# The threshold search of an expert gate: 15 rounds of 3 float32 compares become 8 rounds of up to 15 compares on 16-bit halves

**Trace summary.** How to read it: one execution, slowest core, us unless ns; L and a number is a source line. 1 busy time by engine, 2 the same in 40 slices (tenths; PEclk the granted TensorE clock), 3 DMA queues, 4 the chain that set the end, 5 groups by cost and what they waited for, 6 DMA issues and landing times. The chain is left out here.

```text
span 2571.4 us, 62026 instructions
## 1 busy us (share of the span) xinstructions
PE 2117.6 (82%) x23018; PEld 1733.0 (67%) x23018; DVE 1326.0 (52%) x3195; ACT 859.8 (33%) x2076; POOL 957.0 (37%) x1373
## 2 busy tenths in 40 slices
PE   4699999995336799999968999999999943268993
PEld 3588888884124699999967888888888821035662
DVE  5377777775679222222214666565656654044444
ACT  0134444332127222222313444444444410013552
POOL 5133333331000577777742222222222213711444
PEclk8799999997655799999988999999999976578996
DMA  8200000102040677666630111111111141201335
GB/s 163 61 23 24 24 24 25 28 23 79 3 137 0 158 174 179 169 174 180 171 79 26 32 31 31 29 30 30 31 31 31 31 120 43 74 16 50 100 99 219
DMA packets 125684, 189.92 MB, mean 74 GB/s; under 512 B 20014, under 2 KB 104348, under 8 KB 124893
## 3 DMA queue, kind: packets, MB, share of 16 engines
q0 software_dynamic: 40512, 100.93, 15.8%
q1 hardware_dynamic: 83550, 86.98, 11.6%
q10 hardware_dynamic: 1536, 0.89, 0.1%
HBM read 137.55 MB, written 60.12 MB: 77 GB/s over the span
## 5 line engine op out<-in xcount | busy, mean ns | idle before, releaser
L1973 PE MATMUL s_p_h<-s_xt,s_w 96*128 96x256 f32 x1152 | 301.7, 384 | 2.6 <-DMA s_w<-in_f_w,s_at 2.6
L941 ACT ACTIVATE a_ex<-a_p_s,a_ntop 128x164 f32<-128x164 f32 (+1 forms) x512 | 168.6, 396 | 372.4 <-DVE a_ntop L864 372.4
L864 DVE TENSOR_REDUCE a_ntop<-a_p_s 128x3 f32<-128x492 f32 x192 | 116.5, 607 | 260.9 <-PE a_p_s L1033 204.3
L1950 ACT ACTIVATE s_hid<-s_p_h,s_w 128x256 f32<-128x256 f32 x288 | 135.9, 474 | 335.3 <-PE s_p_h L1973 275.1
L1984 PE MATMUL s_p_y<-s_w,s_hid 128*128 128x192 f32 x1152 | 238.9, 329 | 6.8 <-ACT s_hid L1950 3.9
L1973 PEld LDWEIGHTS s_p_h<-s_xt,s_w 96*128 96x128 f32 x1152 | 211.8, 193 | 19.9 <-issue 3.0
L1984 PEld LDWEIGHTS s_p_y<-s_w,s_hid 128*128 128x128 f32 x1152 | 204.6, 191 | 26.7 <-ACT s_hid L1950 7.1
L347 DVE TENSOR_TENSOR a_outer<-a_p_e,a_v0x 128x984 f32<-128x984 f32 x128 | 151.4, 1182 | 89.1 <-ACT a_v0x L432 52.9
L1023 PE MATMUL a_p_s<-a_qk,a_qh_a 128*32 128x164 f32 x2688 | 181.0, 308 | 0.0
L1023 PE MATMUL a_p_s<-a_qk,a_qh_b 128*32 128x164 f32 x1344 | 179.7, 306 | 0.0
L1886 POOL DMA_INDIRECT h<-s_y,s_at x96 | 152.8, 1592 | 35.5 <-issue 34.9
(11 more groups left out here) (327 smaller groups left out, 4745.2 us busy)
## 6 DMA issues: line engine op xcount, KB each, us to landing
slots<-in_a_pad SPq DMA_DIRECT2D x32, 272.8 KB, 3.1
s_x<-slots SPq DMA_DIRECT2D x45, 194.0 KB
a_hb<-h SPq DMA_DIRECT2D x128, 63.0 KB
a_hres<-h SPq DMA_DIRECT2D x128, 63.0 KB
s_back<-picked SPq DMA_DIRECT2D x12, 576.0 KB, 8.0
f_h<-h SPq DMA_DIRECT2D x8, 768.0 KB
rows<-f_rows SPq DMA_DIRECT2D x1, 4100.0 KB
h<-a_hnew SPq DMA_DIRECT2D x64, 63.0 KB
```

The costliest lines, as they stand in the source:

```text
L864: nc.vector.tensor_reduce(ntop[0:rows, QG * k:QG * k + n], p_s[0:rows, k % 2, 0:n * T].rearrange("p (i t) -> p i t", i=n), AX, ALU.max, ne ...
L941: a = nc.scalar.activation(ex[k % 3][0:rows, sl, :], p_s[0:rows, k % 2, sl * T:(sl + 1) * T], ACT.Exp, bias=ntop[0:rows, at:at + 1])
L1950: nc.scalar.activation(hid[k % NR][:], p_h[:, k % 2, 0:PC], ACT.Gelu_apprx_tanh, bias=w2[s][:, B1 + k:B1 + k + 1]).then_inc(gelu_done, 1)
L1973: mm = nc.tensor.matmul(p_h[:, k % 2, 0:PC], w1[s][:, g * H0 + k * 128:g * H0 + (k + 1) * 128], xt[s % 2][:, g, :], start=(g == 0), stop=( ...
```

**Old kernel.**

| | before |
|---|---|
| median of 3 runs | 2575.37 us (2565.25 to 2577.56) |
| profiled execution, time | 2573.15 us |
| profiled execution, span | 2571.4 us |
| TensorE matmul busy | 2117.6 us (82%) |
| VectorE busy | 1326.0 us (52%) |
| the 45 counted compares | 671.2 us (first start) to 720.4 us (last start) |
| granted TensorE clock, 671 to 722.8 us | 0.50 |

**Task.**

```python
def _L0_ffn_ref(x, gate_weight, w1, b1, w2, b2):
    ...
    k = S * CAPACITY
    logits = xf @ gate_weight.T
    scores = jax.nn.softmax(logits, axis=-1).T
    vals, idx = jax.lax.top_k(scores.reshape(-1), k)
    gate = jnp.zeros((E * S,), dtype=x.dtype).at[idx].add(vals).reshape(E, S)
    h = jax.nn.gelu(jnp.einsum('sd,edh->esh', xf, w1) + b1[:, None, :], approximate=True)
    out = jnp.einsum('esh,ehd->esd', h, w2) + b2[:, None, :]
    y = jnp.einsum('es,esd->sd', gate, out)
    return y.reshape(Bb, s, d)
```

**Change tried.** The 32 bits of each score are split into a high and a low 16-bit half. Four rounds search the high half (steps 2^10, 2^6, 2^3 and 1, with 15, 15, 7 and 7 candidates), four the low half (steps 2^12, 2^8, 2^4 and 1, with 15 candidates each). Candidates are float32 numbers, and the compares read and write 16-bit tiles. A round's decision is the number of candidates with enough scores, an accumulated output. Before the first round of the low half the scores whose high half is above the one found are counted, the low halves of those whose high half is not equal to it are set to zero, and the number needed is lowered by the count. The rounds are written out instead of looped. The table of candidates that is loaded is smaller, and there are three loads instead of four.

```diff
@@ constants of the file @@
+U16 = mybir.dt.uint16
@@ build_gate0 @@
-        NP = 15
+        passes = [(0, 2 ** b, 2 ** w - 1) for b, w in ((10, 4), (6, 4), (3, 3), (0, 3))]
+        passes += [(1, 2 ** b, 15) for b in (12, 8, 4, 0)]
         logits, gate = t["logits"], t["gate"]
...
+        high = sb("high", [128, E0 * NTILE], U16)
+        low = sb("low", [128, E0 * NTILE], U16)
+        low_kept = sb("low_kept", [128, E0 * NTILE], U16)
+        tested = [sb(f"tested{v}", [128, E0 * NTILE], U16) for v in range(16)]
         ties = sb("ties", [128, E0, NTILE])
         tie_rank = sb("tie_rank", [128, E0 * NTILE])
         before = sb("before", [128, E0 * NTILE])
         room = sb("room", [128, 1])
-        count = sb("count", [128, 3])
-        bits = sb("bits", [128, 3 * NP], I32)
-        bits_f = sb("bits_f", [128, 3 * NP])
-        fits = sb("fits", [128, 3])
+        count = sb("count", [128, 16])
+        grid = sb("grid", [128, 15])
+        fits = sb("fits", [128, 15])
+        passed = sb("passed", [128, 1])
+        half = [sb(f"half{v}", [128, 1]) for v in range(2)]
+        tried = sb("tried", [128, 15])
+        needed = sb("needed", [128, 1])
         found = sb("found", [128, 1], I32)
-        tried = sb("tried", [128, 3], I32)
-        kept = sb("kept", [128, 1], I32)
...
-            dve.wait_ge(loaded, 64)
+            dve.wait_ge(loaded, 48)
             at = expert_softmax(nc, dve, vec, 0, exp_done, logits, shifted, stat, E0)
             nc.vector.tensor_copy(score[:], logits[:].rearrange("p t e -> p e t")).then_inc(vec, 1)
-            nc.vector.memset(found[:], 0).then_inc(vec, 1)
+            for v in range(2):
+                nc.vector.memset(half[v][:], 0.0)
+            nc.vector.memset(needed[:], float(KEPT)).then_inc(vec, 1)
             dve.wait_ge(vec, at + 2)
-            with dve.Fori(0, NP) as i:
-                nc.vector.tensor_tensor(tried[:], found[:].broadcast_to([128, 3]), bits[:, bass.ds(i * 3, 3)],
-                                        ALU.bitwise_or).then_inc(tried_ready, 1)
+            halves = score[:].rearrange("p e t -> p (e t)").bitcast(U16).rearrange("p (n v) -> p n v", v=2)
+            nc.vector.tensor_copy(high[:], halves[:, :, 1]).then_inc(cut_ready, 1)
+            nc.vector.tensor_copy(low[:], halves[:, :, 0]).then_inc(cut_ready, 1)
+            dve.wait_ge(cut_ready, 2)
+            for i, (part, step, n) in enumerate(passes):
+                if i > 0:
+                    dve.wait_ge(half_ready, i)
+                if i > 0 and passes[i - 1][0] != part:
+
+                    nc.vector.tensor_scalar(tested[15][:], high[:], half[0][:], 0.0, ALU.is_gt, ALU.add,
+                                            accum_out=count[:, 15:16]).then_inc(cut_ready, 1)
+                    nc.vector.scalar_tensor_tensor(low_kept[:], high[:], half[0][:], low[:], ALU.is_equal, ALU.mult
+                                                   ).then_inc(cut_ready, 1)
+                    dve.wait_ge(cut_ready, 4)
+                nc.vector.tensor_scalar(tried[:, 0:n], grid[:, 0:n], float(step), half[part][:], ALU.mult, ALU.add
+                                        ).then_inc(tried_ready, 1)
                 dve.wait_ge(tried_ready, i + 1)
-                for v in range(3):
-                    n = nc.vector.tensor_scalar(tested[v][:], score[:], tried[:, v:v + 1].bitcast(F32), 0.0, ALU.is_ge,
-                                                ALU.add, accum_out=count[:, v:v + 1])
-                n.then_inc(counted, 1)
+                for v in range(n):
+                    m = nc.vector.tensor_scalar(tested[v][:], (high, low_kept)[part][:], tried[:, v:v + 1], 0.0,
+                                                ALU.is_ge, ALU.add, accum_out=count[:, v:v + 1])
+                m.then_inc(counted, 1)
                 dve.wait_ge(summed, i + 1)
-                nc.vector.scalar_tensor_tensor(fits[:], p_c[:, 0:3], float(KEPT), bits_f[:, bass.ds(i * 3, 3)],
-                                               ALU.is_ge, ALU.mult).then_inc(fits_ready, 1)
-                dve.wait_ge(fits_ready, i + 1)
-                nc.vector.tensor_reduce(kept[:], fits[:], AX, ALU.max).then_inc(kept_ready, 1)
-                dve.wait_ge(kept_ready, i + 1)
-                nc.vector.tensor_tensor(found[:], found[:], kept[:], ALU.bitwise_or).then_inc(found_ready, 1)
-                dve.wait_ge(found_ready, i + 1)
+                if i > 0 and passes[i - 1][0] != part:
+                    nc.vector.tensor_scalar(needed[:], p_c[:, 15:16], -1.0, float(KEPT), ALU.mult, ALU.add
+                                            ).then_inc(cut_ready, 1)
+                    dve.wait_ge(cut_ready, 5)
+                nc.vector.tensor_scalar(fits[:, 0:n], p_c[:, 0:n], needed[:], 0.0, ALU.is_ge, ALU.add,
+                                        accum_out=passed[:]).then_inc(passed_ready, 1)
+                dve.wait_ge(passed_ready, i + 1)
+                nc.vector.scalar_tensor_tensor(half[part][:], passed[:], float(step), half[part][:], ALU.mult, ALU.add
+                                               ).then_inc(half_ready, 1)
+            dve.wait_ge(half_ready, len(passes))
+            for v in range(2):
+                nc.vector.tensor_copy(found[:].bitcast(U16)[:, 1 - v:2 - v], half[v][:]).then_inc(found_ready, 1)
+            dve.wait_ge(found_ready, 2)
 
             nc.vector.tensor_scalar(above[:], score[:], found[:].bitcast(F32), 0.0, ALU.is_gt, ALU.add,
                                     accum_out=count[:, 0:1]).then_inc(masks_ready, 1)
             nc.vector.tensor_scalar(ties[:], score[:], found[:].bitcast(F32), None, ALU.is_equal
                                     ).then_inc(masks_ready, 1)
             dve.wait_ge(ranks_done, 1)
-            nc.vector.tensor_scalar(room[:], p_c[:, 3:4], -1.0, float(KEPT), ALU.mult, ALU.add).then_inc(vec, 1)
+            nc.vector.tensor_scalar(room[:], p_c[:, 16:17], -1.0, float(KEPT), ALU.mult, ALU.add).then_inc(vec, 1)
 
...
         @block.tensor
         def _(pe):
-            pe.wait_ge(loaded, 64)
-            with pe.Fori(0, NP) as i:
+            pe.wait_ge(loaded, 48)
+            for i, (part, step, n) in enumerate(passes):
                 pe.wait_ge(counted, i + 1)
-                nc.tensor.matmul(p_c[:, 0:3], ones[:], count[:], start=True, stop=True).then_inc(summed, 1)
+                if i > 0 and passes[i - 1][0] != part:
+                    nc.tensor.matmul(p_c[:, 15:16], ones[:], count[:, 15:16], start=True, stop=True)
+                nc.tensor.matmul(p_c[:, 0:n], ones[:], count[:, 0:n], start=True, stop=True).then_inc(summed, 1)
             pe.wait_ge(masks_ready, 2)
-            nc.tensor.matmul(p_c[:, 3:4], ones[:], count[:, 0:1], start=True, stop=True)
+            nc.tensor.matmul(p_c[:, 16:17], ones[:], count[:, 0:1], start=True, stop=True)
             flat = ties[:].rearrange("p e t -> p (e t)")
             nc.tensor.matmul(p_r[:, 0:E0 * NTILE], lower[:], flat, start=True, stop=True)
             nc.tensor.matmul(p_t[:, 0:E0 * NTILE], ones[:], flat, start=True, stop=True).then_inc(ranks_done, 1)
@@ layout @@
-    pairs = (4 ** np.arange(14, -1, -1)[:, None] * np.arange(1, 4)).reshape(-1)
-    c["f0_bits"] = np.broadcast_to(pairs.astype(np.int32), (128, len(pairs)))
-    c["f0_bits_f"] = np.broadcast_to(pairs.astype(f32), (128, len(pairs)))
+    c["f0_grid"] = np.broadcast_to(np.arange(1, 16).astype(f32), (128, 15))
     c["f0_ones"] = np.ones((128, 128), f32)
```

More of the change, by code:

```diff
@@ L1294, in build_gate0 @@
         above = sb("above", [128, E0, NTILE])
-        tested = [sb(f"tested{v}", [128, E0, NTILE]) for v in range(3)]
+        high = sb("high", [128, E0 * NTILE], U16)
+        low = sb("low", [128, E0 * NTILE], U16)
+        low_kept = sb("low_kept", [128, E0 * NTILE], U16)
+        tested = [sb(f"tested{v}", [128, E0 * NTILE], U16) for v in range(16)]
         ties = sb("ties", [128, E0, NTILE])
@@ L1320, in build_gate0 @@
         summed = sem("summed")
-        fits_ready = sem("fits_ready")
-        kept_ready = sem("kept_ready")
+        passed_ready = sem("passed_ready")
+        half_ready = sem("half_ready")
+        cut_ready = sem("cut_ready")
         found_ready = sem("found_ready")
@@ L1329, in _ @@
         def _(sp):
-            for dst, src in ((bits[:], c["bits"]), (bits_f[:], c["bits_f"]), (ones[:], c["ones"]),
-                             (lower[:], c["lower"])):
+            for dst, src in ((grid[:], c["grid"]), (ones[:], c["ones"]), (lower[:], c["lower"])):
                 sp.dma_start(dst, src).then_inc(loaded, 16)
```

**Predicted.** The first gate's threshold search was taken to run alone, so its time counts in full: 49.4 us compares + 12.8 rounds + 2.8 splitting and joining = 65.0 against 51.6, 13 us slower, hence 2588 us, range 2564 to 2596.

**After the run.** Slower: a run takes 0.74% more time than it did.

| | before | after |
|---|---|---|
| median | 2576.34 us (2562.88 to 2585.19, 12 runs) | 2594.32 us (2576.44 to 2608.62, 12 runs) |
| ratio | | 1.0074, 95% interval 1.0048 to 1.0099 |
| profiled execution, span | 2571.4 us | 2581.1 us |
| granted TensorE clock, whole span | 0.896 | 0.891 |
| VectorE busy | 1326.0 us | 1350.7 us |

A forecast was written before the change was run, and what follows sets the result against it.

The forecast's parts named there:

- The 16-bit compare stays at full length: First gate's threshold search: accumulating compares gain no fast mode from 16-bit data, staying 0.475 us apart.
- 104 compares are 49.4 us: First gate's search: 104 compares instead of 45, at 0.475 us each, take 49.4 us.
- A round costs 1.6 us outside its compares: Search rounds, written out: no loop turn, one small operation fewer, accumulating decision; about 1.6 us each, 12.8 for eight.
- 2.8 us for splitting, crossing to the low half and joining: Search: splitting the bits, second count and masked copy in round five, and joining the halves add an estimated 2.8 us.
- The sum: First gate's search: 49.4 + 12.8 + 2.8 = 65.0 us against 51.6, 13 us slower, with nothing beside it to hide that.
- The whole kernel: Whole kernel: predicted 2588 us, range 2564 to 2596; chances slower 0.46, within 0.5% 0.38, faster 0.16.
- The other side: Search: 16-bit compares four elements at a time save 245 ns each; search 40 us, kernel 2563; chance of faster 0.16.

**Why the prediction was right, and where it was loose.**

The main cause: the change bought fewer rounds with more compares, 104 in place of 45, and a compare with an accumulated output runs at full length whatever the width of its data, 551 ns and 0.475 us from one to the next, in float32 as in 16 bits. 59 compares more are 28.0 us; eight rounds at 1.53 us outside their compares in place of fifteen at 2.01 give back 18.0, and splitting the scores, crossing to the low half and joining cost 2.6: 12.6 us more, and the stretch grew by 12.57 (52.14 to 64.71). With all of the change kept but two bits searched in each round (45 compares again) that stretch took 46.85 us and the kernel 2568.3 us, 0.9961 of before, against 2594.3 us and 1.0074 with the change.

- *The 16-bit compare stays at full length.* Right, and this carried the forecast. The argument was that the accumulating float32 compare (551 ns) lacks the fast mode that the plain one (388 ns) has. The plain one it was read from also lacks the second operation, but with both operations it took 386. In a kernel with plain compares added, the plain 16-bit one took 300 ns and the plain float32 one 386, while the accumulating 16-bit one took 551 with its scalar by pointer and 490 with an immediate. The page "VectorE: DVE Perf Modes" of the Trainium skill, in its section "The perf-mode tier table (the rule you actually need)", puts `tensor_scalar` at four times the speed for bf16 in SBUF and at twice for float32. The trace agrees with that order for the plain compare (0.22 us from one to the next in 16-bit integers, 0.30 in float32); the accumulating compare departs from it, with 0.475 us in both widths, and there the measurement decides. The section "What auto-detection actually checks" of the same page of the Trainium skill names a way in which this can be: a built-in operation takes no mode beyond those that the firmware enables for it. No run here shows the firmware; what is shown is that the operation with the accumulated output goes by another name in the trace and gains nothing from 16 bits.
- *104 compares are 49.4 us.* Right: 0.475 us from one to the next in every round.
- *A round costs 1.6 us outside its compares, eight of them 12.8.* Nearly (the round before has four small operations there, not the three that were named): 1.53 us in a round of 15, about 12.2 us for eight, against 2.01 us a round before. What stays is the count's way through TensorE (0.70 us idle before the decision) and the chain of small operations; the 0.42 us of idle time at the turn of the loop are gone, and they are most of the 0.48 us saved.
- *2.8 us for splitting, crossing to the low half and joining.* Right: the stretch of 64.71 us less 49.4, 12.2 and the 0.5 us of the score copy, which was there before, leaves 2.6 us. The fetching that written-out instructions might have added does not show: 15 compares in a row are 0.475 us apart with no idle time.
- *The sum: 13 us more.* The forecast of the search was right: the stretch grew by 12.57 us. The wait for the gate's loads ahead of it was 3.8 us after and 4.0 before (3.5 to 3.8 us in the four kernels with three loads, 4.0 in the two with four), which gives 0.2 us back. In the trace, VectorE's first operation of dispatch starts 9.6 us later and the span ends 9.7 us later; the score copy itself started 3 us earlier in the changed kernel, behind code that is unchanged but for that load.
- *The whole kernel: 2588 us; it took 2594 us.* The measured ratio says 19 us (12.4 to 25.5 by its interval), the stage shows 12.4 (12.57 less 0.2). The 6.6 us between are not in the profiles, and the profiled execution of the changed kernel was a quick one, 2582.89 us, 11 us under its median: from the first operation of dispatch to the end both kernels took the same time, 1839.8 us before (731.6 to 2571.4) and 1839.9 after (741.2 to 2581.1). Nor does a longer search seem to cost more than itself: with 24.7 us of compares added to the kernel before, it took a ratio of 1.0098, which is 25 us (16 to 35 by its interval). And the changed kernel with float32 tiles, whose search is as long within 0.02 us, came out at 1.0033. So the most likely reading is scatter between executions, of which the kernel before alone shows 32 us (2559.68 to 2591.53 in 21 runs); beside the median of those 21 runs, 2578.4 us, that of the changed kernel stands 15.9 us higher and not 19. This is argued and not shown, and since 12.4 us lies at the very edge of the interval, a small cost outside the search is not ruled out. That 2594 us fell inside the range of 2564 to 2596 us is in part luck: it lies 1.7 us below the upper end, which left 8 us for a scatter of this size.
- *The other side: the 16-bit compare takes a faster mode, 245 ns quicker, and the kernel takes 2563 us.* The mode exists, and its size was well judged, but the accumulating compare does not take it: the plain 16-bit compare is 251 ns shorter than the accumulating one (300 against 551), the plain float32 one 165 (386 against 551). At 0.22 us a compare 104 of them would take 22.9 us instead of 49.4, the search would be some 38 us long, and the kernel about 14 us faster than before. That needs compares that do not accumulate, and a count made in some other way, which was not tried.

**What to carry to other kernels.**

How many bits a round of such a search should settle depends on what one compare and one round cost. Each bit more doubles the compares of a round and saves only rounds. Here, at 0.475 us a compare and 1.5 us a round outside them, two bits a round cost (1.43 + 1.48) / 2 = 1.5 us a bit, and four bits (7.13 + 1.53) / 4 = 2.2 us. By the same prices one bit a round would cost 2.0 us a bit and three bits 1.6 (estimates), so by these estimates the two bits of the kernel before were already the best choice. Before narrowing data to make an operation faster, see that this very operation, with its accumulated output, has a fast mode: look in the trace whether the accumulating form already lags behind the plain one on the same operands. The written-out rounds, with one small operation fewer, cost 1.5 us outside their compares against 2.01 in the loop, of which 0.42 was idle time at the loop's turn. That part could be had without more compares: with 45 of them the stretch took 46.85 us against 52.14 before.

**What the runs showed of the hardware.**

- An accumulated output costs the compare its fast mode: on 128 x 328 elements 551 ns in float32 and in 16 bits, against 386 and 300 ns for the plain compare with the same operations and pointer. The read of the accumulator, 83 ns on average, hides under the next compare: the next one starts as the read starts.
- A scalar by pointer (read from a tile) instead of an immediate (a constant in the instruction) costs 61 ns in an accumulating 16-bit compare (551 against 490), and about as much from one to the next (0.475 against 0.41 us).
- The 16-bit halves are cut out of the float32 tile at a stride of two in 0.33 and 0.32 us for 328 elements, and it takes as long when the copy also turns them into float32. The first two lines are from the kernel after, the last two from the one with float32 tiles:

```profile
667.86 0.33 DVE L1355 COPY g_high<-g_score 128x328 uint16<-128x328 uint16 x1
668.11 0.32 DVE L1356 COPY g_low<-g_score 128x328 uint16<-128x328 uint16 x1
...
684.17 0.33 DVE L1355 CAST g_high<-g_score 128x328 f32<-128x328 uint16 x1
684.41 0.32 DVE L1356 CAST g_low<-g_score 128x328 f32<-128x328 uint16 x1
```

- Unchanged stages vary more than this change is worth. The score copy started at 667.4 us in the profile after, and at 682.8 to 688.9 us in those of the four kernels made from these two for the experiments, whose granted TensorE clock in the first 200 us was 0.79 to 0.81 and not 0.90; dispatch to the end took 1839.9 us in the one and 1826.2 to 1836.5 us in the others. Outside the stretch of the search the six profiled executions spent 2516.4 to 2528.5 us. The stretch itself repeats far better: 64.71 and 64.73 us in the two kernels with the same number of compares, and 24.72 us more with 52 compares added, where 52 x 0.475 is 24.70. So a change of this size is judged by its stage; the difference of two single spans can be off by some 12 us.
